# Warp of a two-layer kernel: the product of values and row hats is written channel by channel, from PSUM columns read with a step

### What is the reference?

```python
def _L1_conv_ref(u, w_f1, b_f1, w_f2, b_f2, w_v, b_v):
    B, CIN, COUT, H, W, HEADS = (8, 128, 128, 256, 256, 32)
    CI = COUT // HEADS
    ...
    hmid = jax.nn.relu(_conv1x1(u, w_f1, b_f1))
    flow = _conv1x1(hmid, w_f2, b_f2)
    value = _conv1x1(u, w_v, b_v)
    flow = flow.reshape(Bq, HEADS, 2, H, W).transpose(0, 1, 3, 4, 2)
    flow = flow.reshape(Bq * HEADS, H, W, 2)
    grid = _base_grid(H, W)[None] + flow
    vh = value.reshape(Bq * HEADS, CI, H, W)
    out = _periodic_bilinear(vh, grid)
    return out.reshape(Bq, COUT, H, W)
...
x = x + _L0_conv_ref(_gn(x), ..., 16)
x = x + _L1_conv_ref(_gn(x), ...)
```

### Which lines change?

The product before is stored as (head, row, channel), the four channels of a row side by side, and the sum over rows reads it with a step of four elements. Now the product is stored as (head, channel, row): VectorE reads the PSUM columns with a step of four elements and writes `prod` side by side, the hat weights are read side by side and repeated for each channel, and the sum over rows reads side by side. So that four heads can be written as one axis, TensorE now puts each of the two heads of a matmul at the start of its own half of the PSUM bank. Counts and sizes of all instructions are as before.

```diff
-                    hats = hy[:, k, u, heads.start * YW:heads.stop * YW].rearrange("p (j y) -> p j y", j=CP)
-                    dve.tensor_tensor(prod[:, q % 2, :].rearrange("p (j y c) -> p j y c", j=CP, c=CI),
-                                      pair_bank[q % 2][:, :, 0:2 * YW * CI].rearrange("p j (y c) -> p j y c", c=CI),
-                                      hats.unsqueeze(3).to_broadcast([P, CP, 2 * YW, CI]), ALU.mult
+                    hats = hy[:, k, u, heads.start * YW:heads.stop * YW].rearrange("p (h y) -> p h y", y=YW)
+                    columns = pair_bank[q % 2][:, :, :].rearrange("p j (a s) -> p (j a) s", a=2)[:, :, 0:YW * CI]
+                    dve.tensor_tensor(prod[:, q % 2, :].rearrange("p (h c y) -> p h c y", c=CI, y=YW),
+                                      columns.rearrange("p h (y c) -> p h c y", c=CI),
+                                      hats.unsqueeze(2).to_broadcast([P, 2 * CP, CI, YW]), ALU.mult
                                       ).then_inc(prod_ready, 1)
...
                     dve.tensor_reduce(warped[:, k, u, heads, :],
-                                      prod[:, q % 2, :].rearrange("p (h y c) -> p h c y", y=YW, c=CI), X, ALU.add
+                                      prod[:, q % 2, :].rearrange("p (h c y) -> p h c y", y=YW, c=CI), X, ALU.add
                                       ).then_inc(reduced, 1)
...
-                    ins = nc.tensor.matmul(pair_bank[q % 2][:, j, 0:2 * YW * CI].rearrange("p (a y) -> p a y", a=2),
+                    ins = nc.tensor.matmul(pair_bank[q % 2][:, j, :].rearrange("p (a y) -> p a y", a=2)[:, :, 0:YW * CI],
                                            hx[:, q % 2, j, :],
```

### What does the profiler show before the change?

One profiled execution on the slowest core, in us unless ns is written; L12 is line 12 of the kernel. 1 busy time (PEld: TensorE's weight loads), 2 busy tenths in 40 slices (PEclk: granted clock), 3 DMA queues, 4 the chain that ended last, 5 costly groups with the idle time before them and its releaser, 6 DMA issues.

```text
span 24255.6 us, 356846 instructions
## 1 busy us (share of the span) xinstructions
PE 16870.3 (70%) x75816; PEld 11606.1 (48%) x75816; DVE 18118.5 (75%) x37463; ACT 9226.7 (38%) x24331; POOL 12076.1 (50%) x12390
## 2 busy tenths in 40 slices
PE   5777533777777777777667774337777767777777
PEld 4555422544444454444445553334444444544444
DVE  5444523999999999999854445239999979999998
ACT  2333211444444444444333332124444434444444
POOL 0000000777777777777600000017777777777777
PEclk8888766888888988888878887668888888888888
DMA  2000255222222222222210003542222222222222
GB/s 79 25 26 26 99 162 142 36 36 36 36 36 35 36 36 36 36 36 36 50 57 26 26 25 114 161 130 36 36 36 35 35 31 35 35 36 35 36 36 32
DMA packets 3363110, 1233.49 MB, mean 51 GB/s; under 512 B 2154915, under 2 KB 3336998, under 8 KB 3353894
## 3 DMA queue, kind: packets, MB, share of 16 engines
q1 hardware_dynamic: 2966310, 1122.68, 19.3%
q0 software_dynamic: 395776, 102.11, 4.9%
HBM read 758.52 MB, written 464.91 MB: 50 GB/s over the span
## 4 chain that ended last, share of the span: by engine, by line
DVE 44%; issue 18%; PE 16%; DMA 8%; SPq 6%; POOL 4%; ACT 3%; DVEq 1%; ACTq 0%; POOLq 0%
DVE space_a L995 12%; DVE warped L1007 11%; PE banks L1095 6%; SPq L485 4%; POOL near L629 4%; DMA space_b<-in_x 3%; DVE space_a L906 3%; DMA space_a<-x_scratch 3%; DMA near<-neighbour_table,idx 2%; PE bank L1144 2%; DVE space_a L1028 2%; PE bank L1136 2%; PE bank L1090 2%; DVE space_b L1036 2%; PE banks L1232 1%
## 5 line engine op out<-in xcount | busy, mean ns | idle before, releaser
L629 POOL DMA_INDIRECT near<-neighbour_table,idx x12288 | 11991.4, 976 | 12138.5 <-issue 12040.4
L1232 PE MATMUL banks<-space_b,hx 128*128 128x288 f32 x20480 | 6965.4, 468 | 3829.8 <-DVE space_a L995 2994.8
L1392 ACT ACTIVATE hx<-bank,x_bias_t 128x128 f32<-128x128 f32 x10240 | 3198.5, 363 | 8926.5 <-PE bank L1221 8891.1
L1232 PEld LDWEIGHTS banks<-space_b,hx 128*128 128x128 f32 x20480 | 3947.5, 214 | 5068.0 <-issue 3186.2
L1007 DVE TENSOR_REDUCE warped<-space_a 128x16 f32<-128x576 f32 x5120 | 6005.2, 1173 | 18.9
L995 DVE TENSOR_TENSOR space_a<-banks,space_a 128x576 f32<-128x576 f32 x5120 | 3819.4, 746 | 1232.8 <-issue 1033.1
L1221 PE MATMUL bank<-hmid,wrep 128*128 128x128 f32 x20480 | 3997.5, 322 | 0.0
L1221 PEld LDWEIGHTS bank<-hmid,wrep 128*128 128x128 f32 x20480 | 2952.0, 208 | 689.3 <-issue 163.0
L1397 ACT ACTIVATE hx<-hx 128x256 f32<-128x256 f32 x5120 | 2133.9, 417 | 161.9
L1153 PE MATMUL banks<-wv,space_a 128*128 128x128 f32 x4096 | 775.8, 371 | 1636.7 <-DVE entries L812 1625.4
L1095 PE MATMUL banks<-space_b,win 128*128 128x256 f32 x4096 | 1403.9, 504 | 321.5 <-ACT space_b L1293 321.5
(11 more groups left out here) (133 smaller groups left out, 17504.6 us busy)
## 6 DMA issues: line engine op xcount, KB each, us to landing
neighbour_table<-entries SPq DMA_DIRECT2D x2048, 128.0 KB, 2.0
space_b<-window_table SPq DMA_DIRECT2D x5120, 48.0 KB
near<-neighbour_table,idx POOLq DMA_INDIRECT x12368, 2.3
space_a<-in_x SPq DMA_DIRECT2D x32, 2048.0 KB, 7.7
space_b<-in_x SPq DMA_DIRECT2D x256, 256.0 KB, 2.8
x_scratch<-space_b SPq DMA_DIRECT2D x256, 256.0 KB, 2.2
space_a<-x_scratch SPq DMA_DIRECT2D x32, 2048.0 KB, 7.5
space_a<-x_scratch SPq DMA_DIRECT2D x128, 512.0 KB, 3.6
```

What stands on the lines that cost most here:

```text
L629: pool.indirect_dma_start(near[:, k, u, h, :], None, tables[b][h // TH], bass.IndirectOffsetOnAxis(idx[:, k, u, h:h + 1], 0)).then_inc(gat ...
L1232: ins = nc.tensor.matmul(pair_bank[q % 2][:, j, 0:2 * YW * CI].rearrange("p (a y) -> p a y", a=2), hx[:, q % 2, j, :], win_v[:, k, g * CP ...
L1392: ins = nc.scalar.activation(hx[:, q % 2, j, :], bank[q % 2][:, j * P:(j + 1) * P], ACT.Abs, bias=x_bias_t[:, k, g * CP + j:g * CP + j + 1 ...
```

### How long did it take before?

| what | value |
|---|---|
| median time | 24230.23 us |
| span of the profiled execution | 24255.6 us |
| VectorE (DVE) busy | 18118.5 us, 75% |
| TensorE matmul (PE) busy | 16870.3 us, 70% |
| GpSimd (POOL) busy | 12076.1 us, 50% |
| ScalarE (ACT) busy | 9226.7 us, 38% |

### Did it help?

The edit cost 0.54% of the run time.

The changed kernel takes 24355.2 us (median of three runs, 24346.98 to 24386.52), 125 us more than the 24230.23 us of before. The ratio to the kernel before is 1.0054, 95% interval [1.0041, 1.0068]. The profiled execution has a span of 24384.7 us, 129.1 us more than the 24255.6 us of before.

What follows compares the result with a forecast made beforehand. The prediction took GpSimd's gathers to bound the warp: their number and pace stay, so VectorE's 2.0 ms saving becomes waiting, and only index waits, at most 98.1 us, could shrink. It gave 24225 us, between 24130 and 24330.

Steps and rivals of the forecast that it cites:

- the gathers set the time: In the warp, GpSimd's gathers set the pace: 1.28 us each, 48 a unit, 61.5 us a unit, with no slack.
- The gain on the sum: In VectorE's sum over rows, reading side by side saves an estimated 390 ns, 7.8 us a unit, 2.0 ms in 5,120 steps.
- The stepped read of PSUM: In VectorE's product: may lose time; if it loses as the stepped reduction does, its 746 ns grow by 390, VectorE level.
- The route to slower: In VectorE's product: stepped PSUM read costs 600 ns; idle time hides about 2 of 4.2 us a unit; 560 us more.
- the last term: In GpSimd's gathers: their own length can move the time; 4 ns more or less on 12,288 is 49 us, either way.
- number and their pace: In the warp: gathers keep both whether or not the product slows, so VectorE's gain turns into longer waiting.
- The chance of 0.64: For the whole kernel: time within 0.2% of before, chance 0.64; faster by over 0.2% had 0.2, slower 0.16.

### Why the prediction missed

The main cause of the outcome: the kernel became 125 us slower because GpSimd's 12,288 gathers (line 629) set the time of the warp, and the change moved VectorE's instructions so that the gathers lost more time behind two of them. One is the hat subtraction (line 906: 720 elements, both sources in SBUF), the other the predicated copy that puts gathered sums in place of windowed ones (line 1050, now 1051: 80 elements, four in a row). A gather that begins while such an instruction runs does not end until 0.817 us after that instruction's end; it is called held here. An unheld one takes 943 ns. Gather time rose from 11991.4 to 12148.4 us, by 157.0; the gathers' idle time fell by 27.8; the span rose by 129.1. Two tests show the cause. With a filler reduction of 493 ns behind each sum, which gives VectorE its old timing and keeps the new layouts, the gathers were back at 976 ns each and the kernel at 24258.15 us, beside 24240.78 for the kernel before on the same chip. With the row numbers of the hat subtraction and the gathered sums in PSUM, so that neither instruction has two SBUF sources any more, no gather was held by either, and old and new layout took 24044.92 and 24045.15 us.

- **That the gathers set the time was right.** The prediction read it from GpSimd's gaps: 48 gathers a unit at 1.28 us fill the unit's 61.5 us, and VectorE waits at each unit's end. After the change VectorE's busy time fell by 2109 us (18118.5 to 16009.3), its idle time before the product rose from 1232.8 to 3485.1 us, and none of it reached the end.
- **The gain on the sum was right, a little small.** Scaled from two other reductions, 390 ns were to fall away; it was 427 (1173 to 746).
- **The stepped read of PSUM, left open as free or costly, was all but free.** The product went from 746 to 751 ns. (The product's other two operands changed their layout as well; the 5 ns are for all of it.) The route to slower that the prediction priced, 600 ns more for each product and 24790 us, did not occur; the kernel became slower by another route. Its sum was also off: it let idle time hide about 2 us of 4.2 a unit, but 69.7 us of idle time in the 16.3 units of 1000 us are 4.3 a unit, which would have hidden all of it.
- **The step that failed is the size of the last term,** the gathers' own length. The sum of the prediction kept the gathers' "number and their pace", 976 ns and a gap each, and so moved the time by nothing but 5 us. It named the term, "4 ns more or less on 12,288 of them is 49 us, and other timing on VectorE may shift such collisions either way", and its range of about 100 us either way, up to 24330 us, allows twice that size; no row stood behind the 4 ns. The mean moved by 13 ns, 157 us, and the time came out at 24355.2. The trace of before already held the means to size it: 404 us were lost above 943 ns a gather, 186 of them behind the hat subtraction and 12 behind the predicated copy, and one hold can last most of such an instruction (the longest gather behind a subtraction of 902 ns took 1562 ns, 619 above the usual). It also missed that the collisions do not average out. Gathers start every 1.25 us (0.94 and a gap of 0.30), and VectorE waits at each unit's end for that unit's gathers, so the two engines meet at nearly the same moment of a gather in unit after unit (the counts show the meeting; that this wait is what locks it was not tested). Of 254 groups of predicated copies, 236 started up to 450 ns after a gather before the change, and 197 started 1,050 to 1,200 ns after one, just ahead of the next, once it was made. The time lost behind the copies went from 12 to 92 us, that behind the hat subtraction from 186 to 265. The rows of before did not show which way the holds would move, but they did show that there was room for more than 49 us.
- **The chance of 0.64 for no change within 0.2%** was too high for the same reason: 0.2% is 48 us, which is the mean gather moving by 4 ns at most.

Two statements of the Trainium skill bear on this. "SBUF — State Buffer", section "Who interferes with whom", says that a VectorE instruction with two SBUF inputs contends with a GpSimd instruction that reads SBUF, and that with at most one, outside VectorE's two-port modes, it does not. The runs agree for the tensor-tensor instructions: with one source of the 720-element subtraction moved to PSUM, gathers, which read their indices from SBUF, took 271.5 us less. A cast with one SBUF source did hold gathers, 20.1 us before the change; no run here shows in which mode it ran. The same section infers that such an instruction leaves a DMA's descriptor generation alone; for these indirect DMAs the measurement says otherwise, they lost 186 us before and 265 after behind that one line.

"Advanced Engine Details and Errata", section "Memory Cachelines", says that SBUF has lines of 16 bytes and that an access pattern needs at least two hits on a line to escape a penalty. That agrees with the sum over rows: 1173 ns with a step of 16 bytes, 746 side by side. It gives PSUM lines of 8 bytes and says that non-contiguous patterns slow matmuls there; for VectorE's read the step of 16 bytes went with 5 ns more on 746.

### What carries over to other kernels?

Where GpSimd issues gathers back to back, count its gaps before pricing a VectorE saving. When the gaps are all of its own issuing, as here, a saving on VectorE (2109 us of busy time) brings nothing, and what counts is what lengthens a gather. Compare the mean of a gather with its median: the difference, here 31 ns or 1.6% of the kernel, is time lost behind VectorE, and what was lost grew by 39% (404 to 561 us above 943 ns a gather) when VectorE's timing shifted. Retiming with a filler only brought the old time back; putting one source of two such instructions into PSUM brought either layout to 0.8% below the kernel before.

### What did the runs show of the hardware that was not expected?

- A held gather resumes when VectorE's instruction ends: it ends 0.817 us after that, within 25 ns, for every gather but one among those more than 20 ns too long, in both kernels. An unheld gather takes 943 ns, so an instruction that ends within the first 126 ns (943 - 817) of a gather costs it nothing.
- Whether a gather is held is settled near its start. In the two traces, lines 906, 871 and 872 (two SBUF sources) were under way 1,529 times from at least 38 ns before a gather to at least 150 ns into it, and every such gather was lengthened. Of 444 that began later than that, between 24 ns before a gather's start and 250 ns behind it, none held it. Some predicated copies and weightings of gathered values still held it when they began up to 67 ns behind its start, and none that began later did, up to 250 ns behind it; why they differ is open.
- Back-to-back short instructions can hold it as one long one: four predicated copies of 80 elements, 0.69 us together, lengthened a gather from 0.94 to 1.40 us, though only the first had begun before it; so it was for 196 of the 197 gathers that they held in the changed kernel. Three subtractions of line 906 in a row (0.90 us each) did not chain: the gather went on at the end of the one that had begun before it.
- Instructions with one source in SBUF differ: the product (one source in PSUM, one in SBUF) was under way over the start of 3,239 gathers before the change and 2,359 after, and of all these one was longer. The sum over rows, with its one source in SBUF, held none in 3,704 and 2,239 such cases, while a cast with one source in SBUF held 242 of 242.
- VectorE's product, reading PSUM with a step of four f32 elements, was nearly as fast as side by side (751 and 746 ns for 576 elements), while the same step in SBUF cost the sum 427 ns.
- A kernel was made faster by adding work: 5,120 reductions of 493 ns on VectorE took the changed kernel from 24355.2 to 24258.15 us (the kernel before took 24230.23 us beside the first and 24240.78 beside the second).
